# Dynamic convolution moved into the attention's loop, with a channel's nine taps side by side

### Which function is being tuned?

```python
def _sdconv(query, dw_w, pw_w, pw_b, ak_w, ak_b, pt_w, pt_b):
    b, l, d = query.shape
    x = query.transpose(0, 2, 1)
    dw = jax.lax.conv_general_dilated(x, dw_w, window_strides=(1,), padding=[(PAD, PAD)], feature_group_count=d, ...)
    dwg = dw.reshape(b, H, IPG, l)
    pw = jnp.einsum('bhil,hoi->bhol', dwg, pw_w).reshape(b, d, l) + pw_b[None, :, None]
    conv_attn = pw.transpose(0, 2, 1) * query
    kern = jnp.einsum('blhi,hki->blhk', conv_attn.reshape(b, l, H, IPG), ak_w) + ak_b.reshape(H, K)
    w = jax.nn.softmax(kern, axis=-1)                       # nine weights per token and head
    v = query @ pt_w.T + pt_b
    vp = jnp.pad(v, ((0, 0), (PAD, PAD), (0, 0)))
    win = vp[:, jnp.arange(l)[:, None] + jnp.arange(K)[None, :]]
    return jnp.einsum('blkhd,blhk->blhd', win.reshape(b, l, K, H, IPG), w).reshape(b, l, d)

t = t + _L1_attention ...                                   # the loop
t = t + _L2_attn_ref(_ln_t(t), ...)                         # the dynamic convolution
t = t + _L2_ffn_ref(_ln_t(t), ...)                          # quantised: needs extremes over all images
```

### What was edited?

All of the dynamic convolution is now done by hooks of the attention's loop, image by image, with rings of two images (three windows) in place of buffers for all images; the loop has 56 steps behind the last head, where the last images' work is done. The convolution now has a PSUM bank of its own in the loop, so the scores have two banks, not three. The products are written into a tile of their own, laid out channel by channel with the nine taps side by side; a half image's product is made in three parts and summed by VectorE in two reductions over the innermost nine. TensorE no longer sums windows and GpSimd only adds the sum to the residual. GpSimd, not VectorE, merges the taps with the pointwise weights, before the loop. Four taps, not six, are done by ScalarE and GpSimd, for seven images, not five. The softmax of the weights is done per image, not per two images.

```diff
-    SPREAD, SPREAD_BATCHES = 6, 5
...
-    ADDS = 6
+    WINDOWS = 3
+    SPREAD = 4
+    TAP_ADDS = 6
...
-        WIN = KW * C
-        windows = [view(at, P, [KW, C]) for at in (q_at[2], q_at[2] + WIN, k_at[0], k_at[1])]
-        v_tok = view(q_at[2] + 2 * WIN, P, [2, OWN, C])
-        osum = view(k_at[0] + WIN, P, [C])
-        gsum = view(k_at[0] + WIN + C, P, [4, C])
...
+        merged = conv_view(CH, [KC, KW, CH])
+        qpad = conv_view(CH + 1, [KC, RING, SP_])
+        catt = conv_view(CH + 1, [KC, RING * S])
+        kern = conv_view(P, [RING, OWN, NH, KW])
+        kmax = conv_view(P, [RING, OWN, NH])
+        ksum = conv_view(P, [RING, OWN, NH])
+        v_tok = conv_view(P, [RING, OWN, C])
+        product = conv_view(P, [C, KW])
+        osum = conv_view(P, [OWN, C])
+        taps = [wqkv[0:CH, :, :].rearrange("p k c -> p (k c)")[:, 0:SPREAD * S].rearrange("p (n s) -> p n s", s=S),
+                conv_view(CH, [SPREAD, S])]
+        windows = [conv_view(P, [KW, C]) for _ in range(WINDOWS)]
...
-        SCORE_BANKS = (0, 1, 7)
-        TAIL = 15
...
+        SCORE_BANKS = (0, 1)
+        TAIL = 56
...
-        KERN_AT = (85, 103)
-        VALUES_AT = (84, 87, 92, 98)
-        HALVES_AT = (92, 95, 102, 105)
-        MERGE_AT = (90,)
...
-        SUMMED = 5
-        SLIDING = [("stats", 7)]
-        def adds(b):
-            return ADDS * (min(b, SUMMED) + 1) + (ADDS - 1) * max(b - SUMMED, 0)
-        for n in range(len(HALVES_AT), 2 * NB):
-            before, behind = BESIDE.get(n, ([], []))
-            SLIDING += [*before, *([("sum", SUMMED)] if n == 2 * SUMMED + 1 else []), ("slide", n), *behind]
-            if n % 2 == 0 and n // 2 > SUMMED:
-                SLIDING.append(("sum", n // 2))
-        SLIDING.append(("quantise", 0))
+        def each(at, last=None):
+            return tuple(at + b * NH for b in range(NB - 1)) + ((at + (NB - 1) * NH if last is None else last),)
+        LAST = (NB - 1) * NH
+        VARIANCE_AT, POWER_AT, NORM_AT = each(29, LAST + 28), each(30, LAST + 28), each(31, LAST + 29)
+        TURN_AT, COPY_AT = each(32, LAST + 29), each(33, LAST + 29)
+        VALUES_AT, VALUES_COPY_AT = each(35, LAST + 30), each(36, LAST + 31)
+        TAPS_AT, ADDS_AT = (34, 35), 36
+        CONV_AT = (each(37, LAST + 31), each(39, LAST + 32), each(40, LAST + 33), each(41, LAST + 34))
+        GATE_AT, KERN_AT, MAXIMA_AT, EXP_AT, SOFTMAX_AT = 42, 44, 45, 46, 47
+        WEIGH_AT = ((48, 49, 50), (54, 56, 57))
+        REDUCE_AT = ((51, 52), (58, 59))
+        ADD_AT = (53, 60)
+        STATS_AT = tuple(69 + b * NH for b in range(NB - 2)) + (LAST + 57,)
+        RANGES_AT, QUANTISE_AT = (LAST + 33,), (LAST + 57,)
+        FIRST_ROWS_AT, FIRST_POWERS_AT = (LAST + 63,), (LAST + 63,)
+        EACH_WEIGH = KW // len(WEIGH_AT[0])
+        def conv_bank(b):
+            return 0 if b == NB - 1 else 7
...
-            def load_windows(half):
...
-            def store_values(b):
+            def move_values(b):
+                r, uses = b % RING, b // RING
                 sp.wait_ge(sp_vpad, b + 1)
-                sp.dma_start(v_rows[b * SP_ + PAD:b * SP_ + PAD + S, :].rearrange("(t p) c -> p t c", p=P), v_tok[:, b % 2, :, :])\
-                  .then_inc(v_stored[b % 2], 16)
+                sp.dma_start(v_rows[b * SP_ + PAD:b * SP_ + PAD + S, :].rearrange("(t p) c -> p t c", p=P), v_tok[:, r, :, :])\
+                  .then_inc(v_stored[r], 16)
+                sp.wait_ge(v_stored[r], 16 * (uses + 1))
+                for st in range(OWN):
+                    half = OWN * b + st
+                    after(sp, sp_used, half + 1 - WINDOWS)
+                    sp.dma_start(windows[half % WINDOWS].rearrange("p k c -> p (k c)"),
+                                 bass.AP(v_rows.tensor, (b * SP_ + st * P) * C, [[C, P], [1, KW * C]])).then_inc(v_loaded[half % WINDOWS], 16)
             sp.wait_ge(v_padded, 16 * 2)
+            load_image(3)
+            load_image(4)
             for b in range(NB):
-                store_values(b)
-                if b:
-                    sp.wait_ge(v_stored[(b - 1) % 2], 16 * ((b - 1) // 2 + 1))
-                    for half in (2 * b - 2, 2 * b - 1):
-                        load_windows(half)
-            load_weights()
-            sp.wait_ge(v_stored[(NB - 1) % 2], 16 * (NB // 2))
-            for half in (2 * NB - 2, 2 * NB - 1):
-                load_windows(half)
+                if b + 5 < NB:
+                    load_image(b + 5)
+                if b == NB - 2:
+                    load_weights()
+                move_values(b)
...
-                for k in range(SPREAD, KW):
-                    pool.tensor_scalar(merged[:, kc, k - SPREAD, :], pw_t[:, kc, :], dw_sb[:, kc, k:k + 1], None, ALU.mult)
-            pool.wait_ge(v_padded, 16 * 2)
+                for k in range(KW):
+                    last = pool.tensor_scalar(merged[:, kc, k, :], pw_t[:, kc, :], dw_sb[:, kc, k:k + 1], None, ALU.mult)
+            last.then_inc(sp_merged, 1)
...
-            def sum_values(half):
...
+            def sum_values(b, st):
+                row = res[:, OWN * b + st, :]
+                pool.wait_ge(sp_sum, OWN * b + st + 1)
+                pool.tensor_tensor(row, osum[:, st, :], row, ALU.add).then_inc(sp_added, 1)
+            beside = hooks((POWER_AT, norm_power), (ADDS_AT, add_taps), *((ADD_AT[st], lambda b, st=st: sum_values(b, st)) for st in range(OWN)),
+                           (FIRST_POWERS_AT, lambda _: norm_powers(ln2f, NB - 1)))
+            for i in range(LAST_STEP):
+                for work, n in beside.get(i, ()):
+                    work(n)
...
-                    after(pe, a.mx_ready, j - 2)
+                    after(pe, a.mx_ready, j - 1)
                     q, k = queries(b, j % NH), keys(b, j % NH)
                     for st in range(2):
-                        last = nc.tensor.matmul(ps[:, SCORE_BANKS[j % 3], st * S:(st + 1) * S], q[0:-2, st * P:(st + 1) * P], k[0:-2, :],
+                        last = nc.tensor.matmul(ps[:, SCORE_BANKS[j % 2], st * S:(st + 1) * S], q[0:-2, st * P:(st + 1) * P], k[0:-2, :],
...
-                after(pe, sp_ca, min(b - 1, SPREAD_BATCHES))
-                pe.wait_ge(ln2.ut_ready, ln2.first + b + 2)
+                pe.wait_ge(att.added, b + 1)
...
+            def conv_values(b):
+                pe.wait_ge(ln2.ut_ready, ln2.first + b + 3)
                 if b == NB - 1:
-                    pe.wait_ge(sp_ca, b)
-                for kc in range(KC):
...
-                last.then_inc(sp_conv, 1)
-            def convolve(what):
-                b, part = what
+                    pe.wait_ge(att.mx_ready, NB * NH)
+                else:
+                    after(pe, sp_sub, b)
+                for t in range(OWN):
+                    for kc in range(KC):
+                        last = nc.tensor.matmul(ps[:, conv_bank(b), t * C:(t + 1) * C],
+                                                qpad[0:rows(kc), kc, b % RING, PAD + t * P:PAD + (t + 1) * P],
+                                                pt_t[0:rows(kc), kc, :], start=kc == 0, stop=kc == KC - 1)
+                last.then_inc(sp_vmm, 1)
...
+            def convolve(b, part):
                 if part == 0:
                     pe.wait_ge(sp_merged, 1)
-                    pe.wait_ge(ln2.ut_ready, ln2.first + (NB + 2 if b == NB - 1 else b + 3))
-                    pe.wait_ge(sp_sub, 2)
-                    if b in CONV_BANK:
-                        after(pe, sp_ca, b if b > SPREAD_BATCHES else 0)
-                steps = [(kc, k) for kc in range(KC) for k in range(KW)]
...
-                if part == CONV_PARTS - 1:
+                    pe.wait_ge(sp_vpad, b + 1)
+                    if b == NB - 1:
+                        pe.wait_ge(att.mx_ready, NB * NH)
+                kc, second = divmod(part, KC)
+                spread = b < NB - 1
+                ks = range(SPREAD if spread else 0, KW)
+                middle = len(ks) // 2
+                bank, query = ps[0:CH, conv_bank(b), kc * S:(kc + 1) * S], qpad[0:CH, kc, b % RING, :]
+                for k in ks[middle:] if second else ks[:middle]:
+                    last = nc.tensor.matmul(bank, merged[:, kc, k, :], query[:, k:k + S], start=k == ks[0], stop=not spread and k == ks[-1])
+                if second and spread:
+                    pe.wait_ge(sp_depth, TAP_ADDS * b + TAP_ADDS - (KC - 1 - kc))
+                    last = nc.tensor.matmul(bank, pw_t[:, kc, :], catt[0:CH, kc, b % RING * S:(b % RING + 1) * S], start=False, stop=True)
+                if part == len(CONV_AT) - 1:
                     last.then_inc(sp_conv, 1)
...
-            def sum_window(b):
...
-            def turn_weights(_):
-                pe.wait_ge(sp_first, NB - SUMMED)
+            def turn_weights():
+                pe.wait_ge(att.p_ready, NB * NH)
...
-                      hooks((NORM_AT + 1, turn_norm), (POINT_AT, pointwise), (KERN_AT, kernels), (VALUES_AT, conv_values)))
```

(139 more changed lines are left out.)

188 lines of the change are left out of this document (53 added, 135 removed).

### What does the profiler show before the change?

How to read it: one execution, slowest core, us unless ns; L and a number is a source line. 1 busy time by engine, 2 the same in 40 slices (tenths; PEclk the granted TensorE clock), 3 DMA queues, 4 the chain that set the end, 5 groups by cost and what they waited for, 6 DMA issues and landing times.

```text
span 576.1 us, 7267 instructions; the slowest of 8 cores (567.3 to 576.1 us)
## 1 busy us (share of the span) xinstructions
PE 424.0 (74%) x2449; PEld 303.9 (53%) x2449; DVE 389.0 (68%) x866; ACT 215.1 (37%) x445; POOL 148.3 (26%) x190
## 2 busy tenths in 40 slices
PE   2264968999788889899987689954527552865997
PEld 1221333739766656577765567754413142443797
DVE  3699574665286667867676877878886898764342
ACT  1242331111226456778755101000417760553332
POOL 4220020303002200543354744464400063100000
PEclk9755879797859889999997679987655767667699
DMA  5300002569777636650044408592000017500000
GB/s 124 99 1 0 2 0 65 183 215 267 239 187 206 153 93 135 138 141 2 3 152 142 133 14 252 146 248 101 1 1 1 0 38 182 165 0 1 1 1 15
DMA packets 38791, 55.39 MB, mean 96 GB/s; under 512 B 6572, under 2 KB 34706, under 8 KB 37730
## 3 DMA queue, kind: packets, MB, share of 16 engines
q1 hardware_dynamic: 36320, 52.93, 33.1%
q10 hardware_dynamic: 2434, 1.99, 1.3%
HBM read 37.42 MB, written 12.44 MB: 87 GB/s over the span
## 4 chain that ended last, share of the span: by engine, by line
PE 42%; DVE 26%; DMA 11%; SPq 9%; issue 5%; ACT 5%; POOL 1%; ACTq 0%; DVEq 0%; POOLq 0%
DMA q_slot<-nmx_rows 6%; PE ps L1188 4%; SPq L575 3%; PE ps L1428 3%; PE ps L931 3%; PE ps L1080 3%; PE ps L1418 3%; PE ps L1172 3%; DMA arena<-in_L_ffn_b_dram 3%; SPq L563 2%; PE ps L949 2%; DVE arena L2236 2%; PE ps L1119 2%; PE ps L962 2%; DVE arena L2095 2%
## 5 line engine op out<-in xcount | busy, mean ns | idle before, releaser
L1792 DVE TENSOR_REDUCE nmx<-ps 128x2 f32<-128x512 f32 x96 | 63.6, 679 | 35.8 <-PE ps L931 35.5
L1452 ACT ACTIVATE arena<-ps 128x512 f32<-128x512 f32 x96 | 55.9, 589 | 49.1 <-PE ps L949 48.6
L949 PE MATMUL ps<-q_slot,k_slot 114*128 114x256 f32 x192 | 44.9, 319 | 9.1 <-DMA q_slot<-nmx_rows 8.1
L931 PE MATMUL ps<-k_slot,q_slot 112*128 112x256 f32 x192 | 46.4, 337 | 3.3 <-DMA q_slot<-arena 3.3
L931 PEld LDWEIGHTS ps<-k_slot,q_slot 112*128 112x128 f32 x192 | 33.7, 216 | 11.6 <-issue 8.0
L949 PEld LDWEIGHTS ps<-q_slot,k_slot 114*128 114x128 f32 x192 | 31.1, 201 | 15.8 <-DMA q_slot<-nmx_rows 9.8
L840 POOL TENSOR_TENSOR arena<-arena 96x256 f32<-96x256 f32 x30 | 20.7, 727 | 53.4 <-ACT arena L1595 53.4
L2095 DVE TENSOR_TENSOR arena<-arena 128x1728 f32<-128x1728 f32 x16 | 31.7, 1990 | 3.1 <-DMA arena<-v_rows 3.0
L1119 PE MATMUL ps<-arena,wqkv 96*96 96x512 f32 x64 | 32.5, 672 | 1.6 <-issue 1.6
L962 PE MATMUL ps<-arena 128*17 128x256 f32 x384 | 27.3, 405 | 0.0
L1134 PE MATMUL ps<-arena,rel_bd 96*96 96x128 f32 x128 | 24.7, 371 | 3.2 <-DVE arena L1977 3.2
(11 more groups left out here) (335 smaller groups left out, 1003.4 us busy)
## 6 DMA issues: line engine op xcount, KB each, us to landing
arena<-v_rows SPq DMA_DIRECT2D x16, 864.0 KB, 7.8
k_slot<-scr_k_top SPq DMA_DIRECT2D x12, 192.0 KB, 3.8
q_slot<-scr_q_top SPq DMA_DIRECT2D x12, 192.0 KB, 4.6
arena<-in_L_ffn_w_dram SPq DMA_DIRECT2D x1, 2304.0 KB, 13.1
q_slot<-arena SPq DMA_DIRECT2D x18, 96.0 KB, 2.5
res<-in_x_dram SPq DMA_DIRECT2D x4, 384.0 KB, 6.5
k_slot<-arena SPq DMA_DIRECT2D x8, 192.0 KB
v_rows<-arena SPq DMA_DIRECT2D x8, 192.0 KB, 2.4
```

Of the source, the lines that this page charges most:

```text
L931: last = nc.tensor.matmul(ps[:, SCORE_BANKS[j % 3], st * S:(st + 1) * S], q[0:-2, st * P:(st + 1) * P], k[0:-2, :], start=True, stop=True)
L949: last = nc.tensor.matmul(ps[:, 2 + i % 2, tt * S:(tt + 1) * S], k[:, tt * P:(tt + 1) * P], q[:, :], start=True, stop=True)
L1452: nc.scalar.activation(probs[:, i % 8, :], ps[:, 2 + i % 2, :], ACT.Exp).then_inc(a.p_ready, 1)
L1792: vec.tensor_reduce(mine, ps[:, SCORE_BANKS[j % 3], :].rearrange("p (t s) -> p t s", s=S), AX, ALU.max, negate=True).then_inc(a.mx_ready, 1)
```

### What were the times without the change?

| what | us |
|---|---|
| median of three runs | 578.14 (577.05 to 578.46) |
| the profiled execution, device time | 578.2 |
| the profiled execution, span of its slowest core | 576.1 |
| TensorE matmul busy in the span | 424.0 (74%) |
| VectorE busy | 389.0 (68%) |
| ScalarE busy | 215.1 (37%) |
| GpSimd busy | 148.3 (26%) |

### What was expected?

The prediction took VectorE to bound the kernel: from 235 us, 130.5 - 21 + 37 = 146 us of work, 157 at 93% busy, plus 8 idle, puts the layer norm at 400 us; with an unchanged tail 570 us, range 554 to 592.

### Did it help?

New time over old: 1.0282, so slower.

| | kernel before | changed kernel |
|---|---|---|
| median | 578.3 us (577.05 to 579.45) | 594.64 us (592.78 to 596.37) |
| ratio to before | 1 | 1.0282, 95% interval 1.0241 to 1.0324 |
| span of the slowest core, profiled | 576.1 us | 591.6 us |
| VectorE busy | 389.0 us | 419.3 us |
| TensorE matmul busy | 424.0 us | 417.7 us |

The change made the kernel 2.8% slower. Some executions of any kernel here run a few per cent longer, with the cores of one die at a lower granted clock; the medians are over all executions, the ratios over the others alone. First the second scores on TensorE over the whole trace (duration min/median/max in ns, then first and last start), and the piece of the chain of waits in which the next layer norm's first image is copied (start, us); they answer to the earlier trace rows.

What follows compares the result with a forecast made beforehand.

Steps and rivals of the forecast that it cites:

- Until about 235 us little changes: Trace up to about 235 us, into the attention loop: little was to change there against the kernel before.
- VectorE has a quarter free in the loop, and the convolution moved there makes it the pace-maker: Attention loop: a quarter of VectorE is free; from the third image an image wants some 23 us, making the loop VectorE-bound.
- The new sums take 1.05 us each: Convolution on VectorE: 32 added sums of 864 neighbouring elements, estimated at 1.05 us each, 34 us in all.
- Products in thirds, with smaller softmaxes, cost 3 us more: Convolution on VectorE: smaller softmaxes and products split in thirds were to add 3 us together.
- the strongest way to a slower kernel: Products written nine words apart: about 1.1 us more for each of 16, 18 us; with bank stalls 592 us; slower 0.33.
- 146 us of VectorE's work at 93% busy and 8 us for the last image's chain give a layer norm at 400 us: From 235 us to the next layer norm's first copy: 146 us take 157, plus 8 us idle, giving 400 us.
- the rule: Behind 235 us: VectorE's work taken at 93% busy, plus 8 us idle for the last image's chain, gives the layer norm's start.
- The loop ends near 345 us: Attention loop: VectorE-bound with the convolution inside, it was to end near 345 us, where before it ran to 304.7.
- The tail keeps its length: Everything from the next layer norm's first copy to the end: its length was to stay unchanged.
- Two score banks cost VectorE some stalls, 4 us in the case for slower: Attention loop with only two score banks: VectorE stalls some 4 us more, counted only towards the slower 592 us; slower 0.33.
- The 8 us of gain: Next layer norm's start: 400 us, about 8 us before the 408 us given for the kernel before.
- the overlap: Behind 235 us: remaining work overlaps except the last image's chain, with VectorE 93% busy, so 146 us take 157.

### Why was the prediction wrong?

The prediction was 570 us (554 to 592), a gain; measured were 594.64 us, a loss of 2.8% and above the range.

**The main cause of the loss is the price of the product on VectorE, above all its write nine words apart.** A product of 1728 elements took 1.99 us before; its three thirds now take 3 x 1.27 = 3.81 us, 27.5 us more over the sixteen half images. With the same instructions writing packed words the kernel took 578.9 us, a ratio of 1.0002 to the kernel before in place of 1.0282: taking out the write's stride alone takes back the loss that was measured. With three words between neighbours, not nine, it took 582.4 us (1.0084).

The steps of the forecast one by one:

- *Until about 235 us little changes.* Wrong by some 6 us. The image-length ahead of the first product took 22.1 us on every core in place of 15.0 to 16.1, with TensorE busy 20.2 of it, the convolution's matmuls among its work, and VectorE 13.7. No product had been made by then.
- *VectorE has a quarter free in the loop, and the convolution moved there makes it the pace-maker.* Right for the changed kernel. From 235 us to the next layer norm it is busy 165.2 of 186.5 us, 89%, where it was 131.2 of 174.4, 75%. Three layouts of the product with 73, 81 and 92 us for products and sums gave ratios of 1.0002, 1.0084 and 1.0282, and a fourth (packed products, sums read with a stride of 192 words, 92 us) gave 1.0265.
- *The new sums take 1.05 us each.* Right: 1.043 us.
- *Products in thirds, with smaller softmaxes, cost 3 us more.* This is the step that failed and made the loss: the products alone cost 27.5 us more. About 8 us of it come with the thirds even when packed (40.0 us against 31.7), and 19 with the stride (59.2 against 40.0). The stride had been named with 18 us, as the strongest way to a slower kernel and close to what it measured, but was left out of the sum, though a row of the kernel before showed that a strided read of 864 elements costs 1.64 us, where I put neighbouring ones at 1.05.
- *146 us of VectorE's work at 93% busy and 8 us for the last image's chain give a layer norm at 400 us.* The input was wrong, and the rule held only near the work of the changed kernel. With the 165.2 us that the trace shows it gives 235 + 178 + 8 = 421 us, and the trace has 421.5. But VectorE idles more as its work shrinks. With packed thirds the cores had 141 to 149 us of work and reached the copy 1 to 6 us later than the rule has it; with whole packed products they had 136 to 145 us and reached it 7 to 12 us later, at 396 to 411 us, with VectorE busy 82 to 85% of the stretch in place of 89 to 90. (The forecast set its 400 beside 408 us for the kernel before; the trace has 409.5.)
- *The loop ends near 345 us.* It ended at 337.1 us on the slowest core, from 304.7; more was left for the stretch behind it.
- *The tail keeps its length.* It grew by 2.6 us in the median core (166.4 to 169.0). The chain of waits shows where 1.8 us of it may lie: the last image's statistics, variance and power, once done ahead of the layer norm, now stand in it.

The chain's pieces there (start, us):

```profile
430.48 0.54 DVE bnst L2044 x2
...
431.04 0.26 DVE mv L2051 x2
...
431.32 0.18 DVE veps L2054
...
431.56 0.70 POOL rstd L841
```

- *Two score banks cost VectorE some stalls, 4 us in the case for slower.* In the kernel before, two banks in place of three cost 0.41% (0.04 to 0.77), about 2.4 us.

**The 8 us of gain did not come either, even with the work that the forecast had summed.** With whole, packed products the kernel took 580.0 us, a ratio of 1.0006 (0.9972 to 1.004). No core gained: over all executions that the ratio compares the median core took 572.5 us on average and the slowest 577.6, against 571.8 and 577.2 in the kernel before. The second step that failed is the overlap, VectorE at 93% busy. VectorE had 6.1 us less of products than with packed thirds, and waited 5.9 us more between 235 and 400 us (24.7 against 18.8). Some 6 us had been lost already in the image-length ahead of the products, to TensorE. What would have to go for the gain to come is open. Leaving out eight of the convolution's matmuls an image, an estimated 3.9 us, brought that image-length from 22.1 to 18.7 us, but the kernel took 577.6 us, a ratio of 1.0027 and not different from 1.0006; the changed kernel without them took 592.9 us, 1.0286. This does not clear TensorE: the granted clock fell with the matmuls (0.91 to 0.85 on one core from 170 to 400 us), and TensorE's busy time there fell by 8.4 us in the median core and not by the 27 that seven images would make.

**The size of the pieces matters beside their sum.** The product in one strided instruction of 3.4 us in place of three of 1.27 made the kernel slower, 605.0 us (1.0433), although VectorE had 4.8 us less of products: its waits for scores rose from 5.7 to 11.8 us and those for the kernels' logits (the values that the softmax takes) from 3.1 to 9.3 us, while TensorE's waits for the maxima rose from 0.2 to 3.9. Splitting was worth its fixed cost there. With packed words one instruction of 2.1 us and three of 0.85 gave the same time.

The Trainium skill, "SBUF — State Buffer", section "Specifications (TRN2)", states that SBUF has lines of 16 bytes and that each access that crosses to a new line pays a penalty. The traces agree in direction: 0.85 us packed, 1.02 at 12 bytes, 1.27 at 36 bytes, for 576 float32 words.

### What carries over to other kernels?

Price an access pattern on the write side like one on the read side: a layout that makes a reduction contiguous by scattering its producer moves the cost, and here it moved all of it (59.2 + 33.1 us against 40.3 + 52.1). When a change's one new instruction form has no row in the profile, put the price of the nearest strided row into the sum, not beside it. When work moves into a pipelined loop, count the busiest engine up to the next common point, keep its instructions short against the loop's step, and do not carry its busy share over from one amount of work to another: it was 89% with 165 us of work and 83% with 137. Look too at the engine that has to take the moved matmuls, and compare cores over all timed executions, not in one profile.

### What did the runs show of the hardware?

VectorE's products and GpSimd's additions get in each other's way. In the changed kernel, the first line is VectorE's (start, us), the second GpSimd's, for two adds:

```profile
296.66 1.51 DVE L2022 TENSOR_TENSOR arena<-arena 128x576 f32<-128x576 f32 x1
...
296.36 2.27 POOL L823 TENSOR_TENSOR arena<-arena 96x256 f32<-96x256 f32 x2
```

A product takes 1.19 us in the median and here 1.51, an add 0.73 us in the median and up to 1.66. On this core, of the products that the timeline lists singly, the 18 that no GpSimd operation overlaps took 1.17 to 1.23 us, and the 12 that one overlaps 1.18 to 1.58. So the means of the thirds lie above their medians (1.27 against 1.19 us strided, 0.85 against 0.75 packed). The Trainium skill, "SBUF — State Buffer", section "SBUF: two separate sides", states that a VectorE operation with two SBUF inputs and a GpSimd operation that reads SBUF hold a shared pair of ports in turn, each for its whole instruction; the longer adds agree with that. How much of the kernel's time this costs was not tested.
